# Graph attention layer over a dense mask: two accumulating matmuls with the same weights joined into one of 129 columns

**Profiler page.** One profiled execution on the slowest core, in us unless ns is written; L12 is line 12 of the kernel. 1 busy time (PEld: TensorE's weight loads), 2 busy tenths in 40 slices (PEclk: granted clock), 3 DMA queues, 4 the chain that ended last, 5 costly groups with the idle time before them and its releaser, 6 DMA issues.

```text
span 1158.3 us, 42011 instructions
## 1 busy us (share of the span) xinstructions
PE 1119.5 (97%) x18308; PEld 911.0 (79%) x18308; DVE 1055.2 (91%) x1051; ACT 920.5 (79%) x1345; POOL 471.7 (41%) x495
## 2 busy tenths in 40 slices
PE   5989999999999999999999999999999999999993
PEld 4667878777888888888888888888888888888882
DVE  4789999999998999998999899999898999999996
ACT  3668888888888888888888888888888888888881
POOL 1314444446400540071045027045081545485896
PEclk9999999999999999999999999999999999999997
DMA  9037777669888888888888888888888888888851
GB/s 296 2 117 247 247 242 241 224 223 314 274 251 262 252 270 256 256 258 262 259 254 268 254 256 265 259 253 269 253 261 262 261 262 261 262 262 259 267 180 38
DMA packets 147417, 279.74 MB, mean 242 GB/s; under 512 B 5473, under 2 KB 15329, under 8 KB 147233
## 3 DMA queue, kind: packets, MB, share of 16 engines
q1 hardware_dynamic: 145040, 273.43, 77.1%
q0 software_dynamic: 1040, 3.41, 0.8%
q10 hardware_dynamic: 1152, 0.20, 0.1%
HBM read 272.83 MB, written 4.19 MB: 239 GB/s over the span
## 4 chain that ended last, share of the span: by engine, by line
PE 94%; issue 2%; DVE 2%; ACT 0%; POOL 0%; ACTq 0%; DVEq 0%; POOLq 0%
PE pt_ps L629 19%; PE adj_t L596 10%; PE sc L576 10%; PE sc L575 10%; PE sc L579 10%; PE acc_j L603 6%; PE acc_j L604 6%; PE acc_j L602 6%; PE acc_i L603 5%; PE acc_i L604 5%; PE acc_i L602 5%; PE pt_ps L551 1%; PE acc_i L560 1%; PE acc_j L560 0%; DVE f_b L425 0%
## 5 line engine op out<-in xcount | busy, mean ns | idle before, releaser
L425 DVE TENSOR_TENSOR f_b<-f_b 128x1024 f16<-128x1024 f32 x272 | 391.4, 1439 | 0.0
L352 ACT COPY p_t<-pt_ps 128x512 f32<-128x512 f32 x480 | 257.6, 588 | 141.6 <-PE pt_ps L629 141.6
L338 ACT ACTIVATE f_b<-sc 128x512 f32<-128x512 f32 x544 | 325.0, 598 | 36.7 <-PE sc L579 17.8
L432 DVE SCALAR_TENSOR_TENSOR p_i<-adj_t,f_b 128x1024 f32<-128x1024 bf16 x272 | 330.6, 1215 | 11.7 <-DVE f_b L425 8.1
L343 ACT ACTIVATE f_b<-f_b,cols 128x1024 f32<-128x1024 f32 x272 | 313.7, 1153 | 8.9
L443 DVE SCALAR_TENSOR_TENSOR p_j<-ring,f_b 128x1024 f32<-128x1024 f32 x240 | 297.6, 1240 | 0.0
L629 PE MATMUL pt_ps<-ident_f,p_j 128*128 128x128 f32 x1920 | 256.5, 277 | 0.0
L274 POOL TENSOR_TENSOR rden<-acc_s,minus_one 128x4 f32<-128x4 f32 x13 | 14.7, 1133 | 488.6 <-DVE acc_s L459 478.3
L575 PE MATMUL sc<-xt 128*128 128x512 f16 x544 | 206.4, 379 | 1.2 <-DVE xt L398 1.2
L576 PE MATMUL sc<-xt 128*128 128x512 f16 x544 | 206.4, 379 | 0.0
L579 PE MATMUL sc<-xt 128*128 128x512 f16 x544 | 206.3, 379 | 0.0
(11 more groups left out here) (100 smaller groups left out, 1661.5 us busy)
## 6 DMA issues: line engine op xcount, KB each, us to landing
ring<-in_adj_dram SPq DMA_DIRECT2D x256, 1024.0 KB, 5.5
res<-in_x_dram SPq DMA_DIRECT2D x8, 512.0 KB, 7.4
out_dram<-res POOLq DMA_DIRECT2D x13, 256.0 KB, 3.9
out_dram<-res SPq DMA_DIRECT2D x1, 768.0 KB, 4.1
wt<-in_L_gnn_Wt_dram ACTq DMA_DIRECT2D x1, 64.0 KB, 6.2
w<-in_L_gnn_W_dram ACTq DMA_DIRECT2D x2, 32.0 KB, 6.4
b<-in_L_gnn_b_dram ACTq DMA_DIRECT2D x2, 32.0 KB, 6.0
cols<-in_L_gnn_gamma_dram ACTq DMA_DIRECT2D x1, 0.5 KB, 2.9
```

Of the source, the lines that this page charges most:

```text
L338: nc.scalar.activation(f_b[:, u % NF, h * GW:(h + 1) * GW], sc[(2 * u + h) % NSC][:, :], ACT.Tanh, scale=0.5 / (HS * HS)).then_inc(tanh_do ...
L425: tt(f.bitcast(F16)[:, 0::2], f, f.bitcast(BF16)[:, 1::2], ALU.subtract).then_inc(split_done, 1)
L432: stt(out=p_i[:, u % 2, :], in0=adj_t[:, :], scalar=0.0, in1=f_b[:, u % NF, :], op0=ALU.is_gt, op1=ALU.mult).then_inc(masked_i, 1)
```

**Old kernel.**

- median of 3 runs: 1159.07 us (1158.8 to 1160.05)
- the profiled execution's own time: 1160.11 us
- its span: 1158.3 us
- PE (TensorE matmul) busy: 1119.5 us, 97%
- PEld (TensorE weight load) busy: 911.0 us, 79%
- DVE (VectorE) busy: 1055.2 us, 91%
- ACT (ScalarE) busy: 920.5 us, 79%
- POOL (GpSimd) busy: 471.7 us, 41%
- chain of waits that ended last, PE's share: 94%
- HBM: 239 GB/s over the span

**Computes.**

```python
mean = jnp.mean(H, axis=0)
var = jnp.var(H, axis=0)
Hn = (H - mean) * jax.lax.rsqrt(var + BN_EPS) * gamma + beta
Hx = Hn @ Wt + bt
e = jax.nn.sigmoid(Hx @ Hx.T)
mask = jnp.ceil(A * 0.01) > 0
Am = jnp.where(mask, e, NEG_FILL)
Am = Am.at[idx, idx].set(1.0)
Aw = jax.nn.softmax(Am, axis=1)
out1 = _leaky_relu(Hn @ W1 + b1)
out2 = _leaky_relu(Aw @ (Hn @ W2 + b2))
return jnp.concatenate([out1, out2], axis=-1)
# and around it:
x = _layernorm(x + _L0_gnn_ref(x, adj, ...), axis=-1)
```

**Change tried.** In `weigh`, blocks 0 to 2 of a group take both halves of G in one matmul of 129 columns, so that the product with the lower half gets 64 PSUM columns of its own. Block 3 keeps its three matmuls, since four blocks of 129 columns would not fit the 512 columns of the accumulator. An accumulator is thus 3 x 129 + 65 = 452 columns wide and not 260, and so is a group of `acc_s` and each flush. When a group is complete, the lower parts of blocks 0 to 2 are added to the upper ones: one more instruction for each group on GpSimd, three on VectorE at the end, where the reciprocal and the scaling are also one for each group in place of one for all three. `gf` and `leak`, used only ahead of the main loop, are put into `p_t` and `cent`.

```diff
+    NW = GB - 1
+    AW = NW * GC + AC
...
-        acc_s = sb("acc_s", [P, NB, AC], F32)
+        acc_s = sb("acc_s", [P, NG * AW + GC - AC], F32)
...
-        gf = sb("gf", [P, 2, GB, DH], F32)
-        leak = sb("leak", [P, 2, GB, DH], F32)
+        gf = p_t[:, 0, 0:2 * GB * DH].rearrange("p (s b n) -> p s b n", s=2, b=GB)
...
+        leak = cent[:, :, :].rearrange("p (s c) n -> p s (c n)", s=2).rearrange("p s (b n) -> p s b n", b=GB)
...
+        def group_sums(i):
+            return acc_s[:, i * AW:(i + 1) * AW]
+
+        def blocks(i):
+            return acc_s[:, i * AW:i * AW + GB * GC].rearrange("p (b n) -> p b n", b=GB)
...
                 tt(rden[:, :], acc[:, :, DH], minus_one[:, :], ALU.pow).then_inc(epi_step, 1)
+                tt(acc[:, 0:NW, 0:DH], acc[:, 0:NW, 0:DH], acc[:, 0:NW, AC:GC], ALU.add).then_inc(epi_step, 1)
+                n += 1
...
             def sums(acc):
-                return acc[:, 0:GB * AC].rearrange("p (b n) -> p b n", b=GB)
-
-            def group(i):
-                return acc_s[:, i * GB:(i + 1) * GB, :]
+                return acc[:, 0:AW]
...
-                tt(group(i), sums(acc_i), group(i), ALU.add).then_inc(flushed, 1)
+                tt(group_sums(i), sums(acc_i), group_sums(i), ALU.add).then_inc(flushed, 1)
...
-                tt(group(j), sums(acc_j), group(j), ALU.add).then_inc(flushed, 1)
+                tt(group_sums(j), sums(acc_j), group_sums(j), ALU.add).then_inc(flushed, 1)
...
-            then(nc.vector.reciprocal(rden_l.rearrange("p (b o) -> p b o", o=1), acc[:, :, DH:AC]))
+            for i in range(ON_POOL, NG):
+                b, acc = (i - ON_POOL) * GB, blocks(i)
+                then(nc.vector.reciprocal(rden_c[:, b:b + GB, :], acc[:, :, DH:AC]))
+                then(tt(acc[:, 0:NW, 0:DH], acc[:, 0:NW, 0:DH], acc[:, 0:NW, AC:GC], ALU.add))
             dve.wait_ge(last_step, n[0])
-            then(tt(att_l, acc[:, :, 0:DH], bc(rden_l, DH), ALU.mult))
+            for i in range(ON_POOL, NG):
+                b, acc = (i - ON_POOL) * GB, blocks(i)
+                then(tt(att_l[:, b:b + GB, :], acc[:, :, 0:DH], bc(rden_l, DH)[:, b:b + GB, :], ALU.mult))
...
-            def weigh(acc, col, words, gblk, first):
+            def weigh(acc, b, words, gblk, first):
...
                 hi, lo = words.bitcast(BF16)[:, 1::2], words.bitcast(F16)[:, 0::2]
-                mm(acc[:, col:col + AC], hi, g[:, gblk, 0:AC], start=first, stop=False, skip_group_check=True)
-                mm(acc[:, col:col + DH], hi, g[:, gblk, AC:GC], start=False, stop=False, skip_group_check=True)
+                col = b * GC
+                if b < NW:
+                    mm(acc[:, col:col + GC], hi, g[:, gblk, :], start=first, stop=False, skip_group_check=True)
+                else:
+                    mm(acc[:, col:col + AC], hi, g[:, gblk, 0:AC], start=first, stop=False, skip_group_check=True)
+                    mm(acc[:, col:col + DH], hi, g[:, gblk, AC:GC], start=False, stop=False, skip_group_check=True)
                 return mm(acc[:, col:col + AC], lo, g[:, gblk, 0:AC], start=False, stop=True, skip_group_check=True)
...
-                        m = weigh(acc, b * AC, p_i[:, u % 2, (h * GB + b) * P:(h * GB + b + 1) * P],
+                        m = weigh(acc, b, p_i[:, u % 2, (h * GB + b) * P:(h * GB + b + 1) * P],
                                   gj * GB + 2 * t + h, fresh and h == 0 and b == 0)
...
-                        m = weigh(acc_j, (2 * t + h) * AC, p_t[:, o % 2, (h * GB + b) * P:(h * GB + b + 1) * P],
+                        m = weigh(acc_j, 2 * t + h, p_t[:, o % 2, (h * GB + b) * P:(h * GB + b + 1) * P],
                                   gi * GB + b, t == 0 and h == 0 and b == 0)
```

More of the change, by code:

```diff
@@ L165, in gnn_kernel, with h1_place @@
         mean_l, var_l, rden_l = (f_b[:, 3, 64 * q:64 * q + NLB] for q in range(3))
-        LAST_STEPS = 6 + 3 * NLB
+        LAST_STEPS = 4 + 3 * (NG - ON_POOL) + 3 * NLB
+        def group_sums(i):
+            return acc_s[:, i * AW:(i + 1) * AW]
+        def blocks(i):
+            return acc_s[:, i * AW:i * AW + GB * GC].rearrange("p (b n) -> p b n", b=GB)
+        def h1_place(i):
+            return acc_s[:, i * AW:i * AW + GB * DH].rearrange("p (b n) -> p b n", b=GB)
         def loads_of(v, h):
@@ L227, in first_half @@
                 pool.wait_ge(h1_made, i + 1)
-                h1 = acc_s[:, i * GB:(i + 1) * GB, 0:DH]
+                h1 = h1_place(i)
                 if i:
@@ L271, in _ @@
                 lower = rows[:, :, DH:D]
-                acc = acc_s[:, i * GB:(i + 1) * GB, :]
+                acc = blocks(i)
                 pool.wait_ge(flushed, row_complete(i))
                 tt(rden[:, :], acc[:, :, DH], minus_one[:, :], ALU.pow).then_inc(epi_step, 1)
+                tt(acc[:, 0:NW, 0:DH], acc[:, 0:NW, 0:DH], acc[:, 0:NW, AC:GC], ALU.add).then_inc(epi_step, 1)
+                n += 1
                 pool.wait_ge(epi_step, n + 1)
@@ L410, in bias_both @@
                    ).then_inc(gf_made, 1)
-                tt(acc_s[:, i * GB:(i + 1) * GB, 0:DH], ps[:, :, 0:DH], bias[:, :, 0:DH].to_broadcast([P, GB, DH]), ALU.add
+                tt(h1_place(i), ps[:, :, 0:DH], bias[:, :, 0:DH].to_broadcast([P, GB, DH]), ALU.add
                    ).then_inc(h1_made, 1)
@@ L455, in flush_row @@
                     dve.wait_ge(out1_made, 1)
-                    nc.vector.tensor_copy(group(i), sums(acc_i)).then_inc(flushed, 1)
+                    nc.vector.tensor_copy(group_sums(i), sums(acc_i)).then_inc(flushed, 1)
                     return
                 dve.wait_ge(flushed, flush_no[("i", i)])
-                tt(group(i), sums(acc_i), group(i), ALU.add).then_inc(flushed, 1)
+                tt(group_sums(i), sums(acc_i), group_sums(i), ALU.add).then_inc(flushed, 1)
             def flush_column(v, u):
@@ L467, in flush_column @@
                     dve.wait_ge(out1_made, j + 1)
-                    nc.vector.tensor_copy(group(j), sums(acc_j)).then_inc(flushed, 1)
+                    nc.vector.tensor_copy(group_sums(j), sums(acc_j)).then_inc(flushed, 1)
                     return
                 dve.wait_ge(flushed, flush_no[("j", v)])
-                tt(group(j), sums(acc_j), group(j), ALU.add).then_inc(flushed, 1)
+                tt(group_sums(j), sums(acc_j), group_sums(j), ALU.add).then_inc(flushed, 1)
             for i in range(NG):
@@ L503, in _ @@
             lower = rows[:, :, DH:D]
-            acc = acc_s[:, ON_POOL * GB:NB, :]
+            rden_c = rden_l.rearrange("p (b o) -> p b o", o=1)
             dve.wait_ge(flushed, len(flush_no))
             dve.wait_ge(masked_j, OFF[U])
-            then(nc.vector.reciprocal(rden_l.rearrange("p (b o) -> p b o", o=1), acc[:, :, DH:AC]))
+            for i in range(ON_POOL, NG):
+                b, acc = (i - ON_POOL) * GB, blocks(i)
+                then(nc.vector.reciprocal(rden_c[:, b:b + GB, :], acc[:, :, DH:AC]))
+                then(tt(acc[:, 0:NW, 0:DH], acc[:, 0:NW, 0:DH], acc[:, 0:NW, AC:GC], ALU.add))
             dve.wait_ge(last_step, n[0])
-            then(tt(att_l, acc[:, :, 0:DH], bc(rden_l, DH), ALU.mult))
+            for i in range(ON_POOL, NG):
+                b, acc = (i - ON_POOL) * GB, blocks(i)
+                then(tt(att_l[:, b:b + GB, :], acc[:, :, 0:DH], bc(rden_l, DH)[:, b:b + GB, :], ALU.mult))
             dve.wait_ge(last_step, n[0])
```

**After the run.** Change in run time: -0.79%.

| | before | after |
|---|---|---|
| median of 6 runs each | 1159.61 us | 1150.22 us (1149.85 to 1152.48) |
| ratio | | 0.9921, 95% interval 0.9911 to 0.9931 |
| the profiled execution's own time | 1160.11 us | 1152.48 us |
| its span | 1158.3 us | 1150.6 us |
| PE busy | 1119.5 us, 97% | 1107.6 us, 96% |

The change took off 0.8%, 9.4 us. The profiled execution after the change was the slowest of its six, 2.3 us above their median, so its trace may show longer waits than a typical execution has.

The account below looks back on a forecast made before the run. The prediction took TensorE to bound the kernel: 1159.1 - 11.3 (joined pairs) + 1.2 and 1.3 (longer end and PE waits) = 1150.3 us, range 1146.5 to 1156.5.

Parts of the forecast that it names:

- TensorE bounds the kernel: Around the change, PE is busy for all 30.00 us of two 30 us stretches; VectorE has 2.89 and 1.28 us left.
- The saving of a pair was 3.3 to 4.1 ns, 10.1 to 12.6 us in all: Product matmuls: a pair costs 60.8 ns, a 129-column matmul 56.7 to 57.5; 3072 pairs, all of the saving on the path.
- What goes away is one matmul start, with the columns streamed equal: In three quarters of the weighing blocks, 3072 pairs of 65 and 64 columns become one matmul of 129.
- A flush grows by 0.2 us, 27 us in all, most of it in idle time: VectorE's flush, 452 elements for 260, grows from 428 ns, 134 times; most fills its 57.2 us of waits for PE.
- PE waits of 1 to 2 us from it: Where GpSimd is busy, longer flushes and faster PE nearly fill VectorE's 1.28 us of slack, so PE waits 1 to 2 us.
- The end grows by 1.2 us: At the kernel's end, reciprocal and scaling split in three and three short adds come between: about 1.2 us more.
- The total: Whole kernel: 1150.3 us, with chances 0.84 faster by over 0.2%, 0.09 within, 0.07 slower.
- The way in which it could have become slower: Beside GpSimd, VectorE becomes the limit and 13 us of longer flushes outweigh the gain: about 1163 us; chance of slower 0.07.

**Why the prediction was right in its total, and where two of its terms were off.**

**The main cause.** In three blocks of four, a 65- and a 64-column matmul with the same weights became one of 129 columns, on TensorE, which is busy nearly all the time and sets the pace. With the joined matmul split again, and all else of the change kept, the kernel took 1163.34 us in place of 1150.22: joining is worth 13.1 us. The rest of the change (wider flushes, additions, the longer end) costs 3.4 us by that same run, beside 1159.93 us for the kernel before, and the whole change took off 9.4 us (ratio 0.9921, 0.9911 to 0.9931). Of the 4.5 ns that a joined pair saves, about 4.0 are what the pair had cost above twice 29.3 ns, the distance to which the product matmuls fell when the 64-column one was made narrower, and only about 0.5 are the start of one matmul less; where the 4.0 come from is open.

**TensorE bounds the kernel: right.** The prediction read this from PE busy for 30.00 us of 30. After the change the time followed the distances of the product matmuls.

**The saving of a pair was 3.3 to 4.1 ns, 10.1 to 12.6 us in all: too small.** The mean distances over the trace before are 29.4 ns after the 65-column matmul, 33.2 after the 64-column one, 29.7 after the third; after the change 58.1 ns follow the 129-column one. A pair cost 62.6 ns and not 60.8, since the prediction gave all three the average of a single stretch of 24, read from two starts printed to 0.01 us. Counted by whole products in the execution with the adding flushes cut to 260 columns, where VectorE hardly holds PE up: 272 row products fell from a mean of 740.3 to 714.0 ns (one at the loop's start, of 1.3 us in both, is among them), 120 column products with all eight blocks joined from 738.9 to 699.6, and 120 with four joined to 723.3. That is 7.1 + 4.7 + 1.9 = 13.7 us, 4.5 ns for each of 3072 pairs. Single products in the timeline show less: the one that the prediction read took 0.73 us, and one with all eight blocks joined, after the change, took 0.71 (603.68 to 604.39), a difference of 0.02 where the means differ by 0.04. Means over hundreds of products are needed for such a term.

**What goes away is one matmul start, with the columns streamed equal: wrong as the reason for most of the gain.** With the 64-column matmul cut to 32 columns, in the kernel before, its distance was 29.4 ns, that of 65 columns to 0.2 ns, where 32 columns less at 2.4 GHz would have taken off 13. So there is a floor of about 29.3 ns for each matmul with its own weights. Two matmuls at the floor would take 58.6 ns, and the joined one takes 58.1: the start is worth about 0.5 ns, an estimate from these means. The other 4.0 ns are the excess of the pair, nearly all of it in the matmul by the lower half, at 33.2 ns. In whole products: with the narrow matmul 24 took 0.701 us, hardly more than the 0.700 of 16 with all blocks joined. The prediction's average over 24 matmuls held part of this excess without knowing it, so that its saving came near is in part luck. The Trainium skill, "TensorE: Matmul & The Clock Gate", section "Back-to-back issue gap", has a floor of about 25 ns, or 60 cycles, for up to 64 columns: the trace agrees that there is one, but at 29.3 ns, and for 65 columns too. The same section gives N / 2.4 + 2.5 ns as the gap of a single matmul by itself, by which 65 columns would take 29.6 and 129 take 56.3 ns, as an estimate; the trace has 29.4 and 58.1, and for 64 columns by the lower G it has 33.2, which that rule would put at 29.2. The measurement decides.

**A flush grows by 0.2 us, 27 us in all, most of it in idle time: right.** It went from 428 to 628 ns, 135 times (the prediction had 134), and VectorE's wait for PE ahead of it from 57.3 to 23.6 us. The 428 ns alone, scaled by the columns, would have given 0.3 us; 0.2 comes out with the 0.96 us of 768 columns beside it. **PE waits of 1 to 2 us from it: about right in size, the cause not resolved.** By the same count of products as above the gain is 5.2 + 4.7 + 1.4 = 11.3 us in the profiled execution, which is 2.4 less than 13.7, and 12.7 us, 1.0 less, in the execution without the additions at the end, which has the same main loop. VectorE is fullest where GpSimd works, with 0.2 us of 30 left, as foretold. With the adding flushes cut to 260 columns the listed waits of PE for the masks fell from 5.3 to 3.6 us, but in the other execution with the wide flush they were 4.4; the median fell by 1.3 us to 1148.92, which the intervals of the two ratios don't resolve.

**The end grows by 1.2 us: too small by more than half.** From the last matmul's start to the end of the span it is 20.7 us in place of 17.8. In the chain, the additions are three pieces:

```profile
1131.02 0.29 DVE acc_s L523
1131.40 1.03 DVE acc_s L523
1132.52 0.72 DVE acc_s L523
```

Their size is the same, and the prediction allowed 1.2 us for all that is added at the end, which three pieces as short as the first (0.29 us each) would fit. The flush ahead of them grew by 0.2 us and the scaling from 0.96 to 1.41. GpSimd's last group runs at that time:

```profile
1130.06 1.04 POOL L304 TENSOR_TENSOR cent<-res,mean 128x512 f32<-128x512 f32 x1
1131.17 1.04 POOL L306 TENSOR_TENSOR sq<-cent 128x512 f32<-128x512 f32 x1
1132.29 4.42 POOL L276 TENSOR_TENSOR sq<-sq 128x256 f32<-128x256 f32 x7
```

The Trainium skill, "GPSIMD Engine Reference", section "1. Specifications", says that GpSimd's SBUF interfaces are shared with VectorE and contended for by VectorE instructions with two SBUF inputs. The main loop after the change agrees: the mask `p_j`, with two inputs from SBUF, takes a mean of 1218 ns where GpSimd is idle meanwhile (at most 1251) and 1314 where it is busy for nine tenths of the time or more (at most 1746), while `p_i`, with one of its two inputs from PSUM, takes 1213 and 1220. The additions at the end have two SBUF inputs as well, and took 0.38, 1.11 and 0.79 us beside GpSimd at work; no run took GpSimd away there, so that this is the cause of their spread is argued and not shown. Nor is VectorE alone there: without the three additions the kernel took 1149.58 us, 0.6 less and not 2, because GpSimd had its last group out at 1137.50 us and VectorE then waited 3.1 us for it in place of 2.5. After the change GpSimd begins its last two groups without a wait, so it doesn't move up as far as TensorE does: its last store was issued 7.5 us earlier (1147.88 to 1140.39 us), the last matmul 10.6.

**The total.** By the traces: 1159.6 - 13.7 + 1.0 + 0.6 + 2.9 = 1150.4 us, beside 1150.2 measured and 1150.3 forecast from 1159.1 - 11.3 + 1.2 + 1.3. The 1.0 is what the products took more with the wide flush in the execution without the end's additions, the 0.6 what all other matmuls of its loop took more than before the change. The total was right to 0.1 us by luck: a saving taken 2.4 us too small was offset by an end taken 1.7 us too cheap, by 0.3 us in the waits, and by 0.5 us in the median of the kernel before, which the forecast had from its first three runs. The side and the engine that sets the pace were right; these two sizes were not, nor was the reason for most of the saving.

**The way in which it could have become slower**, with VectorE as the limit in the half where GpSimd works, did not come about, but it was near: from 960 to 990 us VectorE is 29.82 us busy of 30, and PE idle for 0.35.

**What to carry to other kernels.**

Where TensorE sets the pace and small matmuls share their weights, count a matmul's cost by mean distances of starts over the whole trace, each kind by itself. Joining 65 and 64 columns saved 4.5 ns of 62.6 here, but mostly because one of the two cost 33.2 ns; of two at the floor of 29.3 ns it would have saved about 0.5, an estimate. So before counting starts, look for a kind of matmul that costs more than others of its size. Put the wider accumulator's flush beside the idle time of the engine that empties it, in the stretch where that engine is fullest. At the end of a kernel ask of every engine when it is done: 2.04 us less work on VectorE gave 0.6 us, since another was done as late.

**What the runs showed of the hardware.**

- A matmul of 32 columns with its own weights takes 29.4 ns to the next start, and one of 65 beside it 29.2 to 29.3. Products of 24 such matmuls took 0.701 us, those of 16 of which eight have 129 columns 0.700.
- The matmul by the lower half of G, of 64 columns, takes 33.2 ns where one of 65 takes 29.4; into other columns it was 33.2 again, as the last of a block 32.7. Where its operand begins at a multiple of 16 bytes from the start of `g`, it takes 28.9 and the matmul after it 33.7. The cause is open.
- An exchange of the order of three matmuls, with the same work, cost 5.0 us in one run, most of it in the column products (0.754 in place of 0.739 us).
- The same VectorE addition of 128 x 192 took 0.38 to 1.11 us while GpSimd was at work. A mask of 128 x 1024 with two SBUF inputs took 1218 ns with GpSimd idle and 1314 with it busy, one with an input from PSUM 1213 and 1220.
